# An attention and FFN layer in fp32: the shift of the first layer norm is added by ScalarE instead of GpSimd

**Trace summary.** One profiled execution on the slowest core, in us unless ns is written; L12 is line 12 of the kernel. 1 busy time (PEld: TensorE's weight loads), 2 busy tenths in 40 slices (PEclk: granted clock), 3 DMA queues, 4 the chain that ended last, 5 costly groups with the idle time before them and its releaser, 6 DMA issues.

```text
span 398.2 us, 4658 instructions
## 1 busy us (share of the span) xinstructions
PE 367.1 (92%) x1488; PEld 200.8 (50%) x1488; DVE 214.9 (54%) x314; ACT 154.9 (39%) x238; POOL 120.5 (30%) x85
## 2 busy tenths in 40 slices
PE   7997399794998599999999999999999999999995
PEld 5443154341553345555655555565555575555553
DVE  0788998997999837622542222264222246222235
ACT  2769258258444634222352222235222242222220
POOL 2089493791984403670040000040000004000002
PEclk9999699899799789999999999999999999999999
DMA  7996243051031000000020000011000002000002
GB/s 272 414 411 210 67 150 113 7 202 56 0 107 53 0 2 0 0 0 0 0 107 0 0 0 0 0 54 53 0 0 0 0 0 105 2 0 0 0 0 105
DMA packets 7788, 24.79 MB, mean 62 GB/s; under 512 B 993, under 2 KB 1249, under 8 KB 6753
## 3 DMA queue, kind: packets, MB, share of 16 engines
q1 hardware_dynamic: 7632, 24.40, 17.1%
q10 hardware_dynamic: 144, 0.26, 0.2%
HBM read 20.46 MB, written 4.19 MB: 62 GB/s over the span
## 4 chain that ended last, share of the span: by engine, by line
PE 66%; DVE 22%; issue 6%; ACT 5%; POOL 0%; DVEq 0%; POOLq 0%; ACTq 0%
PE bank L758 20%; PE bank L759 20%; PE bank L767 11%; PE bank L768 11%; DVE raw L352 5%; DVE magic L344 3%; DVE x_all L373 3%; DVE part L322 3%; DVE part L319 2%; ACT attn L556 2%; ACT attn L562 2%; DVE neg_max L360 1%; PE bank L696 1%; DVE gate_q L355 1%; PE bank L721 1%
## 5 line engine op out<-in xcount | busy, mean ns | idle before, releaser
L461 DVE SCALAR_TENSOR_TENSOR attn<-bank,scales,attn 128x512 f32<-128x512 f32 x48 | 36.0, 751 | 124.4 <-PE bank L759 122.2
L767 PE MATMUL bank<-down_q,f_hi 128*128 (+1 forms) x188 | 83.7, 445 | 4.7 <-DVE f_lo L466 4.7
L715 PE MATMUL bank<-attnT,xT 128*128 128x512 f32 x128 | 63.7, 648 | 18.5 <-DVE x_all L373 17.8
L768 PE MATMUL bank<-down_q,f_lo 128*128 (+1 forms) x188 | 75.2, 400 | 0.0
L758 PE MATMUL bank<-hT_hi,gate_q 128*128 128x512 f16 x192 | 74.0, 385 | 0.0
L759 PE MATMUL bank<-hT_lo,gate_q 128*128 128x512 f16 x192 | 73.4, 382 | 0.0
L758 PE MATMUL bank<-hT_hi,up_q 128*128 128x512 f16 x192 | 72.8, 379 | 0.0
L759 PE MATMUL bank<-hT_lo,up_q 128*128 128x512 f16 x192 | 72.8, 379 | 0.0
L631 ACT ACTIVATE attn<-bank,scales 128x512 f32<-128x512 f32 x48 | 32.9, 686 | 82.3 <-PE bank L759 82.0
L634 ACT ACTIVATE f_hi<-attn 128x512 fp32r<-128x512 f32 x47 | 29.7, 632 | 90.6 <-DVE attn L461 90.6
L302 POOL TENSOR_TENSOR y<-y,x_all 128x512 f32<-128x512 f32 x12 | 14.8, 1268 | 142.7 <-DVE y L481 142.7
(11 more groups left out here) (63 smaller groups left out, 339.3 us busy)
## 6 DMA issues: line engine op xcount, KB each, us to landing
raw<-in_w_all SPq DMA_DIRECT2D x18, 512.0 KB, 3.6
x_all<-in_x_rows SPq DMA_DIRECT2D x4, 1024.0 KB, 16.7
xT<-in_x_cols SPq DMA_DIRECT2D x4, 1024.0 KB, 8.0
out_x<-y SPq DMA_DIRECT2D x16, 256.0 KB, 2.0
ctxT<-in_ctx_cols SPq DMA_DIRECT2D x7, 256.0 KB, 9.1
ctxT<-in_ctx_cols ACTq DMA_DIRECT2D x1, 256.0 KB, 3.4
wT<-in_wqk SPq DMA_DIRECT2D x2, 128.0 KB, 3.2
down_s<-in_down_scale SPq DMA_DIRECT2D x1, 256.0 KB, 17.3
```

The costliest lines, as they stand in the source:

```text
L461: nc.vector.scalar_tensor_tensor(fused[:, q, :], gu_bank[q][1][:], col(scales, j * 2 + (IT + q)), silu[:, q, :], ALU.mult, ALU.mult).then_ ...
L715: t = mm(m_bank[l % 2][:], xT[:, (b % 2) * KT + k, l * P:(l + 1) * P], attnT[:, k, :], start=(k == 0), stop=(k == KT - 1))
L767: mm(acc_bank[l][:], hi[:, l * P:(l + 1) * P], rhs, start=start, stop=False)
L768: t = mm(acc_bank[l][:], lo[:, l * P:(l + 1) * P], rhs, start=False, stop=stop)
```

**Old kernel.**

| | before |
|---|---|
| median of 3 runs (lowest to highest) | 399.69 us (399.32 to 399.76) |
| profiled execution: its time / its span | 399.99 us / 398.2 us |
| busy: TensorE matmul, VectorE, ScalarE, GpSimd | 367.1, 214.9, 154.9, 120.5 us |
| share of the chain of waits: TensorE, VectorE, ScalarE, GpSimd | 66%, 22%, 5%, 0% |
| adding the shift (L245), 16 times | 31.6 us of GpSimd, 1993 ns each |
| overflow test (L258), 18 times | 46.1 us of GpSimd, 2560 ns each |

**Task.**

```python
def layernorm(x): return (x - mean(x)) / sqrt(var(x) + 1e-5)

def attention(h, ctx):                       # h: layernorm(x)
    query, key = ctx @ Wq.T + bq, ctx @ Wk.T + bk
    a = softmax(query @ key.T)               # 512 x 512
    return h @ a.T

def ffn(h):
    qmm = lambda v, w, s: (v @ float8_e4m3fn(w)) * s
    return qmm(silu(qmm(h, gate_w, gate_scale)) * qmm(h, up_w, up_scale), down_w, down_scale)

x = x + attention(layernorm(x), ctx)
x = x + ffn(layernorm(x))
```

**Modification.**

`centre` moves from GpSimd's list to ScalarE's, as an activation with the shift as bias. For batch 0 it stands behind the copies of the transposed attention and ahead of `shift_weights(0, 1)`; for batch b+1 behind the last `copy_qk` of stage b and ahead of `layernorm(0)` and the two squares. GpSimd's tests then follow its factors directly.

```diff
--- before.py
+++ after.py
@@ -238,14 +238,6 @@
             nc.gpsimd.memset(y[:], 0.0).then_inc(flaw_clear, 1)
 
 
-            def centre(b):
-
-                pool.wait_ge(ln_done[0], b + 1)
-                for l in range(LT):
-                    nc.gpsimd.tensor_scalar(row(x_all, b * LT + l), row(x_all, b * LT + l),
-                                            ln_shift[:, b, l:l + 1], None, ALU.add).then_inc(centred, 1)
-
-
             def test_weights(j, ms=range(3)):
 
                 for m in ms:
@@ -281,7 +273,6 @@
 
 
             ln_factors(0, 0)
-            centre(0)
             test_weights(0, (0, 1))
             for b in range(NB):
                 if b:
@@ -289,7 +280,6 @@
                 test_weights(b, (2,))
                 if b + 1 < NB:
                     ln_factors(b + 1, 0)
-                    centre(b + 1)
                 test_weights(b + 1, (0, 1))
             ln_factors(NB - 1, 1)
             test_weights(NB, (2,))
@@ -573,6 +563,13 @@
                 normalise(b, 2)
                 normalise(b, 3)
 
+            def centre(b):
+
+                act.wait_ge(ln_done[0], b + 1)
+                for l in range(LT):
+                    xr = row(x_all, b * LT + l)
+                    nc.scalar.activation(xr, xr, ACT.Identity, bias=ln_shift[:, b, l:l + 1]).then_inc(centred, 1)
+
             def layernorm(b):
 
                 s = b + NB
@@ -604,6 +601,7 @@
                 for k in range(NT):
                     copy_attnT(b, k)
                 if b == 0:
+                    centre(0)
                     shift_weights(0, 1)
                     shift_weights(0, 2)
                     square_weights(0, 1)
@@ -616,6 +614,8 @@
                     if b:
                         copy_qk(b + 2, 0)
                     copy_qk(b + 2, 1)
+                if b + 1 < NB:
+                    centre(b + 1)
                 if b == 2:
                     layernorm(0)
                 if b == NB - 1:
```

**Estimate beforehand.** The prediction took VectorE to bound the kernel until about 136 us, then an FFN of fixed length on TensorE. Its terms, +2.9 - 2.4 + 2.0 = +2.5 us, gave 402.2 us, range 397.5 to 405.5 us.

**Effect.** About level: a run takes 0.44% more time than it did.

The change made the kernel a little slower: 400.86 us, the median of 13 runs (400.07 to 402.11), beside 399.32 us (398.68 to 399.81) for the kernel before in as many. The ratio is 1.0044 (95% interval 1.0031 to 1.0057), about 1.8 us. The profiled execution took 400.89 us with a span of 399.1 us.

What follows compares the result with a forecast made beforehand.

Steps and rivals of the forecast that it cites:

- VectorE sets the time of the attention, GpSimd's busy time is worth nothing: Until about 136 us VectorE, busy almost without a gap, sets the time; 31.6 us off GpSimd are worth nothing directly.
- VectorE's first rounding waits 2.9 us longer for ScalarE in stage 0: Stage 0: ScalarE's scaling stands behind four 128x512 activations (2.92 us), so VectorE's rounding at 24.25 us starts about 2.9 us later.
- A test holds up VectorE's roundings and magic steps until it ends: GpSimd's 2.56 us tests stall a magic step and a 128x4 operation: 2.1 + 1.7 = 3.8 us in each of three stages.
- The tests land one or two more stalls in stage 0, about +2 us net: Stage 0: tests that waited behind 8.74 us of shifting now fall among VectorE's roundings and magic steps, about +2 us net.
- Stages 1 to 3 give back 0.8 us each, 2.4 us: Three stages: stalls of 3.4 instead of 3.8 us, and 0.4 us more saved without the shift brushing VectorE: -2.4 us.
- the tests start some 3.5 us earlier in their stage: Three stages: squares wait on ScalarE behind the shift, so tests start only some 3.5 us earlier and meet other VectorE steps.
- The sum: Whole kernel: +2.9 - 2.4 + 2.0 = +2.5 us, giving 402.2 us.
- The FFN behind it has a fixed length on TensorE: The FFN behind VectorE's part, from about 136 us, was taken to have a fixed length on TensorE.
- The way to a faster kernel, tests that meet nothing (391.2 us): Tests land on undisturbed VectorE operations: three times 3.8 us return against 2.9 lost, about 391.2 us; faster by over 0.2%: 0.22.

**Why the prediction came close.**

It said 402.2 us, 2.5 us slower; measured were 1.5 us between the medians and 1.8 by the ratio. The main cause of the outcome is stage 0, the attention of batch 0: with its shift alone moved to ScalarE the kernel took 403.91 us, 5.2 us more than before; with the shifts of batches 1 to 3 alone moved it took 397.38 us, 2.2 us less (by the ratio; 4.8 and 1.7 us between the medians of the same rounds). The change is the two together. The stalls spoken of below are steps of VectorE held up by GpSimd's overflow tests. The marks are starts on VectorE, counted from `ln_mean` of batch 0, as differences to the kernel before.

- **VectorE sets the time of the attention, GpSimd's busy time is worth nothing.** Right: GpSimd lost 29.4 us, and the end followed VectorE's marks up to the start of the FFN.
- **VectorE's first rounding waits 2.9 us longer for ScalarE in stage 0.** The mechanism is right, the term was too large: the wait grew from 1.80 to 4.24 us, 2.44 us. Four shifting activations took 2.60 us; the 2.92 us were read from four others that apply a scale from a tensor too. With the scalings put ahead of the shift the wait was 1.80 us again, but the kernel took only 1.4 us less than the changed one (1.0009 of before instead of 1.0044), since the earlier rounding met a test and took 2.17 us instead of 1.22.
- **A test holds up VectorE's roundings and magic steps until it ends.** Shown: with tests of 8 columns the kernel before took 383.91 us, 15.6 us less, and the magic step of 2.82 us took 0.67. In the changed kernel the same cut brought stage 0's three magic steps from 6.20 to 1.90 us. The Trainium skill (SBUF — State Buffer, "Who interferes with whom") says that VectorE and GpSimd share a pair of ports, held for a whole instruction, and that a VectorE instruction contends when it has two SBUF inputs (with a GpSimd instruction that reads SBUF) or runs in a two-port mode. The tests agree with it: the magic step that started 0.09 us behind a test took 2.82 us. The shift on GpSimd agrees less well: it reads SBUF too, in operations of 1.56 us and more, and a rounding beside it lost 0.38 us at most.
- **The tests land one or two more stalls in stage 0, about +2 us net.** Right: the magic steps took 6.20 us instead of 2.70 (+3.50), two of the three held up; a later rounding no longer met a test (1.15 us less), and the four rounding steps between took 0.66 us less, since no shift ran on GpSimd beside them: +1.7 us. The prediction gave no working for its 2 us, so that the size came out is in part luck.
- **Stages 1 to 3 give back 0.8 us each, 2.4 us.** Right: 0.8, 0.7 and 1.0 us on VectorE's marks. As foretold the stalls moved rather than went: 2.05 + 1.54 us in stage 1 where 2.17 + 1.74 were, and 0.38 us came on top, because no shift of GpSimd ran beside the last rounding any more. That the tests start some 3.5 us earlier in their stage came out at 4.1 us in stages 1 and 2 (they begin 5.6 us behind the second x1 row of the batch, where it was 9.7) but at 1.3 in stage 3, where ScalarE also has the layer norm of batch 0 ahead of its squares; the gain didn't hang on it.
- **The sum.** On VectorE it is 2.44 + 1.69 - 2.50 = +1.63 us, the last mark, against 2.5 foretold: 0.5 less from the wait, 0.3 less from stage 0's stalls, 0.1 more given back by the stages.
- **The FFN behind it has a fixed length on TensorE.** Not exactly: it took 262.9 us in the profiled execution before and 261.8 in the one after, since TensorE idled 4.71 us ahead of the first `down_q` product before and 3.77 after, and then worked at the granted clock of 0.50 for 6 and for 3.5 us. Two executions don't show that the change itself shortened it: the one before took 399.99 us where the 13 timed beside the changed kernel took 399.81 at most, and the 1.5 to 1.8 us between the kernels leave nothing to give back from the +1.63 us on VectorE. The spread is of the size of the effect. The changed kernel's own runs spread as much: nine mostly near 400.6 us at a mean clock of 0.969 or 0.970, four near 402.0 at 0.965. What sends an execution one way or the other wasn't tried.
- **The way to a faster kernel, tests that meet nothing (391.2 us),** didn't come about in any kernel that kept the full tests: in each one the tests of stages 1 to 3 held up at least two steps of VectorE per stage.

The two parts don't quite add up: +5.2 - 2.2 = +3.0 us against 1.8 for the whole (3.1 against 1.5 between medians). On VectorE's marks the parts give 4.1 - 1.7 = +2.4 against +1.63; the difference of 0.8 us is the 0.84 us wait for TensorE at half clock in stage 3 that only the kernel with batches 1 to 3 moved has. The rest doesn't show on VectorE's marks and stays open.

**What to carry to other kernels.**

Look for what an engine off the critical path delays or holds up before crediting its busy time: here 29.4 us off GpSimd were worth nothing, while its tests cost 15.6 us in the kernel before, nearly all by holding up VectorE, and still about 14 us in the one after (1.0044 of the kernel before with full tests, 0.9695 with short ones). Moving work by a few microseconds moves such stalls to the next instructions that can be held up; count them per stage, and don't expect them to vanish. When one move acts differently in the first stage and in the steady ones, do it only where it pays: leaving batch 0 on GpSimd turned a loss of 1.8 us into a gain of 2.2 us.

**What the runs showed of the hardware.**

- A VectorE operation on 128x4 elements, reading every second element, is held up like a large one: 1.91 us beside a test, 0.17 without. Reductions, statistics and sums with an input in PSUM weren't: with and without a test running two reductions took 1.27 us, a statistics step 0.68 to 0.69 and the x1 rows 0.73 to 0.75.
- Where both engines had work queued, they took turns: after the change a rounding step, three magic steps and two tests together filled 30.76 to 38.11 us. The first test took 3.44 us instead of 2.36 beside the rounding step, the first two magic steps then 2.84 and 2.83 us beside the tests, and the third, with no test left, 0.68. The chain of waits of the kernel after the change shows the hold-up of the first magic step as "issue":

```profile
31.91 0.15 DVE magic L334
32.06 2.61 issue
34.67 3.43 DVE magic L334 x2
```

- The shift on GpSimd, with one SBUF input and half the columns, disturbed VectorE much less than a test with two inputs: a rounding took 1.60 instead of 1.23 us beside it, and the shift itself 1.56 to 2.70 us. Which of the two differences decides wasn't tried.
